# Half of the softmax exponentials with bias and sum on ScalarE, the feed-forward gates re-ordered, and the token shift by DMA

## The edit

The scores of the lower eight heads are treated as before, by one subtraction on VectorE, one exponential on ScalarE and one sum on VectorE, each now of half the size. For each of the upper eight heads, ScalarE takes the exponential straight from PSUM with the negated maximum as its bias, and its accumulator output is the sum; they stand in two groups of four behind the second and the third pair of evictions. The factor of 8 on the scores goes into the rotary tables of q. The shifted tokens (xs, xs2) are written by DMA from the sync engine's queue instead of by copies on ScalarE. The layer norm's application, its transpose and the gates stand later in their slot on ScalarE and TensorE, one of GpSimd's two small operations for the bias of the norm goes (VectorE negates the mean instead), and the residual of the feed-forward stands behind the rotation's last product on VectorE.

```diff
-                        if isinstance(b, int) and b == B and j == 0:
-                            if g < 2:
-                                local.shift(g)
-                            if g == 2:
-                                local.squares(0)
+                        if isinstance(b, int) and b == B and (g, j) == (2, 0):
+                            local.squares(0)
...
-            if j == 1 and ffn_at("gate", T) is not None:
+            if j == 3 and ffn_at("gate", T) is not None:
                 use(g, "xn", ffn_at("gate", T))
         if 0 <= T < NTILE:
             use(g, "x", T)
-        if ffn_at("gate", T) is not None:
-            for k in range(3):
-                use(g, "gate", ffn_at("gate", T), k)
         if next_values(T):
             for e in range(2):
                 use(g, "m", *next_values(T), e)
         for it, half, part in out_chunks(T):
             if part == 0:
                 use(o, "attn", it, half)
+        if ffn_at("gate", T) is not None:
+            for k in range(3):
+                use(g, "gate", ffn_at("gate", T), k)
...
+            def shift(T):
+
+                it, t = tile_at(T)
+                base = (it % B) * S + 128 * t
+                c0 = W + 128 * t
+                skip = 1 if t == 0 else 0
+                if T == 0:
+                    sp.wait_ge(s_init, 1)
+                if it < B and t == 0:
+                    sp.wait_ge(dense.s_xF, it + 1)
+                if it >= B and t == 0:
+                    sp.wait_ge(f_free, fi["out", it - B] + 1)
+                if it >= 2:
+                    sp.wait_ge(g_full, gi["x", T - 2 * NT] + 1)
+                elif it == 1:
+                    sp.wait_ge(g_full, gi["qk", T - NT, 0] + 1)
+                sp.dma_start(xs[0:64, it % 2, c0:c0 + 128], x[0:64, base:base + 128]).then_inc(xs_moved[T % NT], 16)
+                sp.dma_start(xs[64:128, it % 2, c0 + skip:c0 + 128], x[64:128, base - 1 + skip:base + 127]).then_inc(xs_moved[T % NT], 16)
+
+            def shift2(it):
+                sp.wait_ge(o_free, oi["attn", it, 1] + 1)
+                if it == 0:
+                    sp.wait_ge(s_init, 4)
+                else:
+                    sp.wait_ge(f_full, fi["ln", it - 1] + 1)
+                base = (it % B) * S
+                sp.dma_start(xs2[0:64, :], x[0:64, base:base + S]).then_inc(xs2_moved, 16)
+                sp.dma_start(xs2[64:128, 1:S], x[64:128, base:base + S - 1]).then_inc(xs2_moved, 16)
...
+                if is_tile(T + AHEAD + 1):
+                    shift(T + AHEAD + 1)
...
+                if T % NT == 2 and T >= NT + 2:
+                    shift2(T // NT - 1)
...
-                nc.gpsimd.tensor_tensor(nmr[:], mv[:, :, 0], rstd[:], ALU.mult).then_inc(shift_done, 1)
-                pool.wait_ge(shift_done, it + 1)
-                nc.gpsimd.tensor_scalar(nmr[:], nmr[:], -1.0, None, ALU.mult).then_inc(nmr_done, 1)
+                pool.wait_ge(neg_done, it + 1)
+                nc.gpsimd.tensor_tensor(nmr[:], mv[:, :, 0], rstd[:], ALU.mult).then_inc(nmr_done, 1)
...
-                if gates is not None:
-                    for k in range(3):
-                        ffn_gate(gates, k)
                 if next_values(T):
...
+                if gates is not None:
+                    for k in range(3):
+                        ffn_gate(gates, k)
...
-            def shift(T):
-
-                it, t = tile_at(T)
-                base = (it % B) * S + 128 * t
-                if it >= B:
-                    act.wait_ge(f_free, fi["out", it - B] + 1)
-                c0 = W + 128 * t
-                skip = 1 if t == 0 else 0
-                if T == 0:
-                    act.wait_ge(s_init, 1)
-                nc.scalar.copy(xs[0:64, it % 2, c0:c0 + 128], x[0:64, base:base + 128]).then_inc(xs_done, 1)
-                nc.scalar.copy(xs[64:128, it % 2, c0 + skip:c0 + 128], x[64:128, base - 1 + skip:base + 127]).then_inc(xs_done, 1)
-
-            def shift2(it):
-                act.wait_ge(o_free, oi["attn", it, 1] + 1)
-                base = (it % B) * S
-                nc.scalar.copy(xs2[0:64, :], x[0:64, base:base + S]).then_inc(xs2_done, 1)
-                nc.scalar.copy(xs2[64:128, 1:S], x[64:128, base:base + S - 1]).then_inc(xs2_done, 1)
...
             def seed_scores(T):
                 act.wait_ge(sub_done, T)
+                act.wait_ge(exp_done, 9 * T)
                 src = mask[:, 0 if T % NT == 0 else 1]
                 for e in range(2):
                     last = nc.scalar.copy(ps_s[:, e], src)
                 last.then_inc(seeded, 1)
 
-            def exps(T):
-                act.wait_ge(sub_done, T + 1)
-                nc.scalar.activation(P[:, T % 2], P[:, T % 2], ACT.Exp, scale=QK_SCALE).then_inc(exp_done, 1)
+            def exps(T, part):
+                if part == 0:
+                    act.wait_ge(sub_done, T + 1)
+                    nc.scalar.activation(P[:, T % 2, 0:8, :], P[:, T % 2, 0:8, :], ACT.Exp).then_inc(exp_done, 1)
+                    if T >= 2:
+                        act.wait_ge(rden_done, T - 1)
+                for h in range(8 + 4 * part, 12 + 4 * part):
+                    nc.scalar.activation(P[:, T % 2, h, :], ps_s[:, 1, h - 8, :], ACT.Exp, bias=neg_max[:, T % 2, h:h + 1],
+                                         accum_out=den[:, T % 2, h:h + 1]).then_inc(exp_done, 1)
...
-                if T == NTILE + 2:
-                    shift2(NIT - 1)
-                if gates is not None:
-                    norm(gates)
                 if T == NTILE:
                     for w in range(4):
                         take_z(T - 1, w)
@@ -1366,36 +1386,32 @@
                         take_qk(T + AHEAD, j)
                     if is_tile(T + 1):
                         take_qkT(T + 1, j)
-                    if j == 1:
-                        if is_tile(T):
-                            exps(T)
-                        if gates is not None:
-                            take_xnT(gates)
+                    if j in (1, 2) and is_tile(T):
+                        exps(T, j - 1)
+                    if j == 1 and gates is not None:
+                        norm(gates)
+                    if j == 3 and gates is not None:
+                        take_xnT(gates)
                 if is_tile(T):
                     take_x(T)
                 if is_tile(T) and is_tile(T + 1):
                     seed_scores(T + 1)
-                if gates is not None:
-                    for k in range(3):
-                        gate(gates, k)
-                    act.preload_act_table_set(LN_EXP)
                 if next_values(T):
                     take_value_weights(*next_values(T))
                 if is_tile(T + 3):
                     first_guess(T + 3)
                 if is_tile(T + AHEAD):
                     squares(T + AHEAD)
-                if is_tile(T + AHEAD + 1):
-                    shift(T + AHEAD + 1)
+                if gates is not None:
+                    act.preload_act_table(ACT.Gelu)
+                    for k in range(3):
+                        gate(gates, k)
+                    act.preload_act_table_set(LN_EXP)
                 if is_tile(T - 1) and T < NTILE:
                     for w in range(4):
                         take_z(T - 1, w)
-                it, t = tile_at(T)
-                if t == 2 and 0 <= it - 1 < NIT - 1:
-                    shift2(it - 1)
...
             def maxima(T):
                 s = ps_s[:].rearrange("p e j k -> p (e j) k")
                 dve.wait_ge(s_full, T + 1)
-                nc.vector.tensor_reduce(ss_max[:], s, AX.X, ALU.max).then_inc(max_done, 1)
+                if T >= 2:
+                    dve.wait_ge(exp_done, 9 * (T - 1))
+                nc.vector.tensor_reduce(neg_max[:, T % 2], s, AX.X, ALU.max, negate=True).then_inc(max_done, 1)
                 dve.wait_ge(max_done, T + 1)
                 if T >= 2:
                     dve.wait_ge(pt_done, T - 1)
-                nc.vector.tensor_tensor(P[:, T % 2], s, each(ss_max[:]).broadcast_to([128, H, 2 * W]), ALU.subtract).then_inc(sub_done, 1)
+                nc.vector.tensor_tensor(P[:, T % 2, 0:8], ps_s[:, 0], each(neg_max[:, T % 2, 0:8]).broadcast_to([128, 8, 2 * W]), ALU.add).then_inc(sub_done, 1)
 
             def sums(T):
-                dve.wait_ge(exp_done, T + 1)
-                nc.vector.tensor_reduce(den[:], P[:, T % 2], AX.X, ALU.add).then_inc(den_done, 1)
+                dve.wait_ge(exp_done, 9 * T + 1)
+                nc.vector.tensor_reduce(den[:, T % 2, 0:8], P[:, T % 2, 0:8], AX.X, ALU.add).then_inc(den_done, 1)
+
+            def invert_sums(T):
                 dve.wait_ge(den_done, T + 1)
-                nc.vector.reciprocal(rden[:, T % 2], den[:]).then_inc(rden_done, 1)
+                dve.wait_ge(exp_done, 9 * (T + 1))
+                if T >= 2:
+                    dve.wait_ge(norm_done, T - 1)
```

(56 more changed lines are left out.)

## The program it belongs to

```python
def shift_tokens(t):
    a, s = jnp.split(t, 2, -1)
    s = jnp.pad(s, ((0, 0), (1, 0), (0, 0)))[:, :-1]
    return jnp.concatenate([a, s], -1)
...
    # local_attention: 16 heads of 64, windows of 32 queries that see 64 keys
    sim = jnp.einsum('bhwie,bhwje->bhwij', bq, bk2) * QK_SCALE      # QK_SCALE = 8
    sim = jnp.where(mask, -jnp.finfo(sim.dtype).max, sim)
    attn = jax.nn.softmax(sim, -1)
    out = jnp.einsum('bhwij,bhwje->bhwie', attn, bv2)
...
    # ffn_layer
    xn = (x - mu) / jnp.sqrt(var + 1e-05) * g + bln
    hg = xn @ W1 + b1
    a, gate = jnp.split(hg, 2, -1)
    return a * jax.nn.gelu(gate, approximate=False) @ W2 + b2
...
for i in range(DEPTH):   # DEPTH = 6
    x = attn_layer(shift_tokens(x), Wqkv[i], q_scale[i], k_scale[i], Wo[i]) + x
    x = ffn_layer(shift_tokens(x), ln_g[i], ln_b[i], W1[i], b1[i], W2[i], b2[i]) + x
```

## Where the time went without the edit

| | us |
|---|---|
| median of 3 runs | 1896.44 (1893.04 to 1897.27) |
| the profiled execution: its own time / its span | 1896.29 / 1894.3 |
| PE busy | 1747.2 (92%) |
| DVE busy | 1713.4 (90%) |
| ACT busy | 1408.2 (74%) |
| POOL busy | 1245.2 (66%) |
| chain that ended last | PE 42%, DVE 33%, POOL 10%, issue 7%, ACT 7% |

### Its profile

One profiled execution on the slowest core, in us unless ns is written; L12 is line 12 of the kernel. 1 busy time (PEld: TensorE's weight loads), 2 busy tenths in 40 slices (PEclk: granted clock), 3 DMA queues, 4 the chain that ended last, 5 costly groups with the idle time before them and its releaser, 6 DMA issues.

```text
span 1894.3 us, 48747 instructions
## 1 busy us (share of the span) xinstructions
PE 1747.2 (92%) x19866; PEld 1002.8 (53%) x19866; DVE 1713.4 (90%) x1751; ACT 1408.2 (74%) x2603; POOL 1245.2 (66%) x916
## 2 busy tenths in 40 slices
PE   7999997688999999999999999999999999999886
PEld 2233322355656566556555655565556555655553
DVE  6787976899999999999999999999999999999954
ACT  0465665588888788878887888788878887888742
POOL 3011114799787778887778777778777788777731
PEclk8699998799999999999999999999999999999999
DMA  5111110000100000100001000010000010000000
GB/s 162 59 52 53 58 41 19 4 7 6 34 12 31 6 18 8 37 31 6 14 9 37 22 18 6 18 33 11 31 6 18 8 37 6 6 15 9 6 6 23
DMA packets 42501, 46.53 MB, mean 25 GB/s; under 512 B 7552, under 2 KB 34432, under 8 KB 42288
## 3 DMA queue, kind: packets, MB, share of 16 engines
q1 hardware_dynamic: 42288, 43.50, 7.7%
HBM read 32.80 MB, written 4.39 MB: 20 GB/s over the span
## 4 chain that ended last, share of the span: by engine, by line
PE 42%; DVE 33%; POOL 10%; issue 7%; ACT 7%; DMA 1%; SPq 0%; DVEq 0%; POOLq 0%; ACTq 0%
DVE rot L1475 6%; PE ps_g L1098 6%; DVE ss L1453 5%; PE ps_g L1142 5%; PE ps_o L1154 5%; PE ps_g L1184 4%; DVE rcos L1461 4%; PE ps_s L1129 4%; POOL rstd L1012 3%; PE ps_f L1194 3%; PE ps_s L364 3%; DVE PT L1447 3%; PE ps_o L381 3%; DVE ss_max L1431 3%; PE ps_g L359 3%
## 5 line engine op out<-in xcount | busy, mean ns | idle before, releaser
L983 POOL TENSOR_TENSOR rsin<-qk,scaled_tab 128x1024 f32<-128x1024 f32 x192 | 456.3, 2400 | 25.9 <-issue 25.9
L1098 PE MATMUL ps_g<-wqk,xs 128*128 128x512 f32 x768 | 415.5, 624 | 31.5 <-ACT qk L1291 11.2
L1154 PE MATMUL ps_o<-zT,M 128*128 128x256 f32 x1536 | 348.2, 380 | 0.0
L1154 PEld LDWEIGHTS ps_o<-zT,M 128*128 128x128 f32 x1536 | 289.4, 190 | 70.4 <-issue 29.0
L1336 ACT COPY zT<-ps_g 128x512 f32<-128x512 f32 x384 | 197.2, 600 | 166.5 <-PE ps_g L1142 165.9
L1107 PEld LDWEIGHTS ps_g<-ident,rot 128*128 128x128 f32 x1536 | 195.7, 144 | 212.2 <-issue 159.1
L1007 POOL TENSOR_TENSOR Pl<-Pl,rden_l 128x1024 f32<-128x1024 f32 x96 | 184.6, 1923 | 114.7 <-DVE rcos L1468 102.0
L1291 ACT COPY qk<-ps_g 128x512 f32<-128x512 f32 x376 | 223.9, 596 | 44.4 <-PE ps_g L1098 37.0
L1107 PE MATMUL ps_g<-ident,rot 128*128 128x128 f32 x1536 | 235.6, 278 | 2.8 <-ACT xnT L1349 2.3
L1461 DVE TENSOR_TENSOR rcos<-qk,scaled_tab 128x2048 f32<-128x2048 f32 x96 | 225.8, 2352 | 9.9
L1475 DVE TENSOR_TENSOR rot<-rcos,rn 128x2048 f32<-128x2048 f32 x96 | 234.2, 2440 | 0.4 <-issue 0.3
(11 more groups left out here) (145 smaller groups left out, 2863.9 us busy)
## 6 DMA issues: line engine op xcount, KB each, us to landing
wqk<-in_wqk SPq DMA_DIRECT2D x24, 256.0 KB, 3.0
Q<-q_parts SPq DMA_DIRECT2D x48, 96.0 KB
K<-k_parts SPq DMA_DIRECT2D x48, 96.0 KB
xw<-xw SPq DMA_DIRECT2D x96, 48.0 KB, 1.8
wvT<-in_wvT SPq DMA_DIRECT2D x6, 512.0 KB, 4.3
wo<-in_wo SPq DMA_DIRECT2D x6, 512.0 KB, 4.9
scaled_tab<-in_tab SPq DMA_DIRECT2D x24, 128.0 KB, 2.1
w<-in_w SPq DMA_DIRECT2D x6, 341.0 KB, 3.2
```

The lines of the kernel that those rows point to most:

```text
L983: nc.gpsimd.tensor_tensor(r4[:, :, :, e, :], n4[:, :, :, 1 - e, :], sin[:, :, :, e, :].broadcast_to([128, 2, H, DH // 2]), ALU.mult).then_ ...
L1098: nc.tensor.matmul(bank_g("qk", T, j)[:], xs[:, it % 2, W + 128 * t:W + 128 * t + 128], wqk[:, S * j:S * j + S], start=True, stop=True).th ...
L1154: last = nc.tensor.matmul(ps_o[:, 0:256], M[(it // B) % 2][:, h, :], zT[:, h, 256 * half:256 * half + 256], start=h == 0, stop=h == H - 1)
```

## Forecast, written ahead of the run

TensorE (61.78 us) and VectorE (61.51) were taken to share the bound of a 64 us turn (one batch element of one layer); TensorE's 61.8 plus 1.2 makes about 63, saving about 26 us over 24 turns: 1870 us, range 1815 to 1925.

## On the chip

New time over old: 1.0486, so slower.

The changed kernel took 1987.2 us (median of 4, 1982.52 to 1993.7) against 1896.07 us before: a ratio of 1.0486, 95% interval 1.0453 to 1.0518. It is about 91 us slower, 3.8 us for each of the 24 turns. The prediction was 1870 us, range 1815 to 1925.

The account below looks back on a forecast made before the run.

Parts of the forecast that it names:

- the re-order only removes a wait: Feed-forward norm moved later in its slot, one GpSimd operation dropped: TensorE's transpose wait, about 1.7 us a turn, should go.
- the norm's wait: TensorE idle at the normalised feed-forward input's transpose, behind ScalarE work awaiting GpSimd's pow chain: about 1.7 us a turn.
- The norm's transpose: Transpose of the normalised feed-forward input on TensorE: its wait of about 1.7 us a turn should go.
- VectorE's relief: Half the subtraction and sum leave VectorE, less a small negation: about 4.6 us a turn, to 57 us, no longer a bound.
- ScalarE's load: 32 small exponentials a turn at 0.3 to 0.5 us each, 12 us in all; ScalarE comes to about 60 us.
- TensorE's wait in the middle of the evictions: Exponentials amid ScalarE's evictions make TensorE, with four banks, wait some 0.3 us a slot, 1.2 us a turn.
- The sum: TensorE's 61.8 plus 1.2 makes about 63 us a turn instead of 64; 24 turns save about 26 us.
- The rival named as the strongest: Accumulating exponentials cost 0.5 us or more each; ScalarE has 64 us, a turn takes 65, time 1920 us; slower: chance 0.32.
- 3.4 us a turn of ScalarE's time: Shift copies and their twins leave ScalarE, 3.4 us together; the DMA shifts, issued a slot ahead, should stay off the path.

## Afterwards

### Why the prediction was wrong

The main cause of the loss is the new order of the feed-forward in the slot, and in it the place of the gates. The gate matmuls fill three of the four shared PSUM banks. ScalarE empties them only behind the guess of the inverse norms, the squares and a table load, and the next work of TensorE, the z matmuls (attention weights times inputs), needs all four banks. It waits 2.8 us a turn for that (53.9 us over 19 turns, a wait that did not exist before), and in 11 of the 19 it then does its first work at a lower clock: in one of them 3.64 us at a granted clock of 0.57 for what else takes 2.00. With only the order put back, the changed kernel took 1904 us instead of 1987; the order alone on the kernel before made 1980 us of 1896; with only ScalarE's gates moved ahead of guess and squares, it took 1923 us.

Point by point:

- The step that failed is that the re-order only removes a wait. The prediction took TensorE's 61.8 us of work a turn, added 1.2 for the exponentials and nothing for the new order: all of the idle time of before, with the 1.7 us of the norm's wait in it, was to go. I followed the norm's wait for GpSimd and did not ask, for the operations that moved, who needs their banks next. In the order of before, the attention output, 3.6 us of TensorE work without these banks, stands between the gate matmuls and z, and ScalarE empties the gates in its shadow. The change puts that work ahead of the gate matmuls, so nothing covers the evictions. TensorE's idle time went from 3.1 to 6.8 us a turn. That is 3.7 of the 4.4 us that a steady turn lost (63.1 to 67.5 us); the rest is the slower clock behind the wait.
- The norm's transpose did not stop waiting. ScalarE's wait for GpSimd ahead of the norm, 31.9 us over 1300 us before, is gone, as the prediction said. But the transpose waits for a bank, and ScalarE empties that bank behind the longer exponentials and the norm itself: 35.0 us over 1300 us, against 27.9 before. With the order put back, while the rest of the change stayed, this wait was 0, and 32.0 us of waiting stood at the next two steps in its place.
- VectorE's relief was right in size: the subtraction went from 4.9 to 2.8 us a turn (four of 0.69), the sum from 4.7 to 2.6 (four of 0.64); less 0.16 for the negation that is 4.0 us a turn instead of the 4.6 forecast, since half the columns took 55 to 57% of the time. In the changed kernel the freed time became waiting: VectorE's maxima waited 204 us for scores instead of 32.
- ScalarE's load was somewhat overestimated: 12 us a turn for 32 exponentials, where a pair of exponential and accumulator read takes 0.29 us, 9.4 us a turn. In the Trainium skill, ScalarE: Activation LUTs, section What ACT_TABLE_LOAD costs, an exponential with a bias operand is put at 280 ns plus 0.833 ns a column, 333 ns for 64. The trace has 296 to 417 ns of duration, 352 in the mean, near that, and less from one to the next.
- TensorE's wait in the middle of the evictions was about right: 1.2 us a turn forecast; the waits at the transpose of x (the slot's tokens) and at the value weights rose from 6.3 to 35.0 us over 1300 us, 1.5 us a turn more. The gain still did not come where the order was right: with the order of before put back the kernel took 1904 us, and TensorE's idle time was 3.7 us a turn, not the 1.2 of the sum.
- The sum has two small slips as well. 61.78 plus 1.2 is 1.0 us less than 64, which over 24 turns is 24.5 us and not 26. And a steady turn was 63.1 us and not 64, with TensorE busy for 60.0 of it.
- The rival named as the strongest, exponentials of 0.5 us each that make ScalarE the bound, gave the right side for the wrong reason. A pair takes 0.29 us, and ScalarE is busy 57 of 68 us. With the exponentials of before put back, the changed kernel still took 1945 us.

The exponentials are not harmless: they cost 43 us in the changed kernel (1945 to 1987) and some 60 alone on the kernel before (1896 to 1959). The order costs some 84 us alone and 83 with the rest of the change around it. The whole change costs only 91 because its third part, the shift by DMA with the small parts (one GpSimd operation less, the residual behind the rotation on VectorE), is a gain: 55 us on the kernel before with the exponentials (1959 to 1904), and 36 us on the one with the new order (1980 to 1945). The prediction had it only as 3.4 us a turn of ScalarE's time and no direct saving. This part was not run alone on the kernel before, and how it divides between the DMA and the small parts was not tried either; both stay open.

The table load is part of the chain: the Trainium skill, in the same section, gives 1283 ns for it, and the trace has 1283 ns for all of them. It also gives 1380 ns for a drain that comes with it; here the next operation follows within 0.02 us, and the load begins 0.02 us after the squares end, so the trace shows no drain.

### What to carry to other kernels

Before moving an operation in a software pipeline, write down which shared PSUM bank it fills, which engine empties it, what stands in front of that eviction, and which work of TensorE needs the bank next; keep work that needs none of the banks between the fill and the next need. Do not count on time back from an engine that is relieved (VectorE by 92 us here) where another one ends the slot's last wait. A wait that is gone at one step can stand at the next, so compare the sum of the waits. A wait of TensorE can cost more than its length, so look at the granted clock and the duration of the matmuls right behind it, over all turns and not in one. When parts of a change pull in opposite ways, only the runs of the single parts show it: here a part that gains some 36 to 55 us hid most of what the exponentials cost.

### What the runs showed of the hardware

- With the gates moved ahead on ScalarE, the 16 z matmuls took 2.00 us behind all 19 idle times of 0.88 us. In the changed kernel they took 2.68 to 3.79 us behind 11 of 16 idle times of 3.10 us and 2.00 behind the other 5; with the new order alone they took 3.56 us behind one of 3.45 us. The granted clock was 0.57 in one of these stretches and 0.54 in another. In 8 of the 11 cases the score matmuls that came next were slow too, 1.69 to 2.05 us instead of 1.48. In the changed kernel the z matmuls are busy 213.3 us in all against 193.5 before.
- Shorter idle times can have the same effect: in the kernel with the exponentials alone the matmuls of the value weights, always behind an idle time of 1.5 us, took 1.16 us three times, 2.08 us four times and 1.37 to 1.46 us three times.
- The accumulator output of ScalarE is an instruction of its own in the trace, 0.25 us long and overlapped with its neighbours: a pair takes 0.29 us, an exponential of 64 columns without it 0.20 us.
- Copies within the core's memory by DMA, 64 partitions at 32 KB, landed 1.9 us after their issue (median), and no wait of TensorE is put down to them in the steady part of any of these kernels.
